# Five weight products in three split float32r terms, in a graph-network kernel on one core

### What is the reference?

```python
x = _layernorm(x + _L0_gnn_ref(x, adj, L0_gnn_W), axis=-1)      # relu([x, adj @ x / deg] @ W.T)
x = _layernorm(x + _L1_gnn_ref(x, adj, ...), axis=-1)           # two hypergraph convs: 256 -> 512, relu, norm, 512 -> 256
x = _layernorm(x + _L2_gnn_ref(x, adj, L2_gnn_W, L2_gnn_b), axis=-1)   # adj @ (x @ W + b) / neighbours
x = _layernorm(x + _L3_gnn_ref(x, adj, L3_gnn_W, L3_gnn_a), axis=-1)   # elu(softmax attention @ (x @ W))
```

### What was edited?

conv2, l2 and l3 become split products as well. ScalarE's copies of their stationary operands out of PSUM become roundings to float32r, VectorE subtracts to get the low parts, and the three weights are rounded and split once at the start. The first norm's scale and shift goes from one VectorE operation to two ScalarE operations. The stage lists of the four compute engines are reordered and some lags change.

```diff
             def conv2_product(g):
-                made(pe, sh_kept, g)
+                r = g % 2
+                made(pe, sh_split, g)
                 freed(pe, y_ready["l1b"], g, 1)
-                product(bank_conv2, sh_t[:, g % 2], w2_centred, HT, conv2_done)
+                if g == 0:
+                    pe.wait_ge(w2_split, 1)
+                split_product(bank_conv2[:, 0:F], [chunk(sh_hi[:, r], c) for c in range(HT)],
+                              [chunk(sh_lo[:, r], c) for c in range(HT)], w2_hi, w2_lo, conv2_done)
...
             def step(s):
-                stage_begun(l0_project, s, 1)
                 stage(l3_aggregate, s, 5)
-                stage(l2_aggregate, s, 4)
+                stage(l2_aggregate, s, 3)
                 stage(adjacency, s, 0)
+                stage(conv2_aggregate, s, 2)
+                stage(l2_product, s, 3)
                 stage(l3_product, s, 5)
-                stage(l2_product, s, 4)
-                stage(conv2_aggregate, s, 3)
-                stage(conv1_aggregate, s, 2)
-                stage(l0_aggregate, s, 1)
-                stage(conv2_product, s, 3)
-                stage(l3_sources, s, 4)
-                stage(conv1_product, s, 2)
-                if s == 2:
+                stage(conv1_aggregate, s, 1)
+                stage(conv2_product, s, 2)
+                stage(conv1_product, s, 1)
+                if s == 1:
                     constant_rows()
+                stage_begun(l0_project, s, 0)
+                stage(l3_sources, s, 3)
+                stage(l0_aggregate, s, 0)
...
-            def keep_sh(g):
+            def round_sh(g):
                 made(act, sh_done, g)
                 freed(act, conv2_done, g)
-                act.activation(sh_t[:, g % 2], bank_sh[:], ACT.Copy).then_inc(sh_kept, 1)
+                act.activation(sh_hi[:, g % 2], bank_sh[:], ACT.Copy).then_inc(sh_rounded, 1)
...
+            def l0_norm(g):
+                made(act, shift_std_ready["l0"], g)
+                freed(act, sx_done, g)
+                freed(act, base_ready, g)
+                scale_shift(g, "l0", x1[:, g % 2])
...
-            def l0_norm(g):
-                made(dve, rstd_ready["l0"], g)
-                freed(dve, sx_done, g)
-                freed(dve, base_ready, g)
-                norm_apply("l0", x1[:, g % 2], mean_shift["l0"][:, g % 2, 0:1], g)
...
+            def split_sh(g):
+                r = g % 2
+                made(dve, sh_rounded, g)
+                freed(dve, conv2_done, g)
+                dve.tensor_tensor(sh_lo[:, r], bank_sh[:], sh_hi[:, r].bitcast(F32),
+                                  ALU.subtract).then_inc(sh_split, 1)
...
+            def split_ax(g):
+                r = g % 2
+                made(dve, ax_rounded, g)
+                freed(dve, l2_done, g)
+                dve.tensor_tensor(ax_lo[:, r], bank_agg[:, 0:KT * P], ax_hi[:, r].bitcast(F32),
+                                  ALU.subtract).then_inc(ax_split, 1)
...
             def step(s):
-                stage(power, s, 5, "l2")
-                stage(power, s, 8, "l3")
+                stage(power, s, 4, "l2")
+                stage(power, s, 3, "l1b")
+                stage(power, s, 7, "l3")
+                stage(power, s, 2, "l1a")
+                stage(power, s, 1, "l0")
+                stage_group_begun(scale_edges, s, -1)
+                stage_group_begun(scale_group, s, 0)
                 stage_begun(split_xt, s, 0)
-                stage(power, s, 4, "l1b")
-                stage(power, s, 2, "l0")
-                stage_group_begun(scale_edges, s, -1)
-                stage_group_begun(scale_group, s, 1)
-                stage(power, s, 3, "l1a")
-                stage(add_eps, s, 4, "l2")
+                stage(add_eps, s, 3, "l2")
```

More of the change, by code:

```diff
@@ L49, in build @@
         w2_centred = sb("w2_centred", [P, HT, F])
+        w2_hi = sb("w2_hi", [P, HT, F], F32R)
+        w2_lo = sb("w2_lo", [P, HT, F], F32R)
         wl2 = sb("wl2", [P, KT, F])
         wl3 = sb("wl3", [P, KT, F])
+        wl2_hi = sb("wl2_hi", [P, KT, F], F32R)
+        wl2_lo = sb("wl2_lo", [P, KT, F], F32R)
+        wl3_hi = sb("wl3_hi", [P, KT, F], F32R)
+        wl3_lo = sb("wl3_lo", [P, KT, F], F32R)
         wl3_t = sb("wl3_t", [P, KT, F])
@@ L102, in build @@
         s_scaled = sb("s_scaled", [P, 2, P])
-        sh_t = sb("sh_t", [P, 2, HT * P])
+        sh_hi = sb("sh_hi", [P, 2, HT * P], F32R)
+        sh_lo = sb("sh_lo", [P, 2, HT * P], F32R)
         bias_row = sb("bias_row", [P, 2, F])
@@ L108, in build @@
         x2_b = sb("x2_b", [P, 2, F])
-        ax_t = sb("ax_t", [P, 2, KT * P])
+        ax_hi = sb("ax_hi", [P, 2, KT * P], F32R)
+        ax_lo = sb("ax_lo", [P, 2, KT * P], F32R)
         y2 = sb("y2", [P, 2, F])
@@ L120, in build @@
         att_t = sb("att_t", [P, 2, P])
-        ax3_t = sb("ax3_t", [P, 2, KT * P])
+        ax3_hi = sb("ax3_hi", [P, 2, KT * P], F32R)
+        ax3_lo = sb("ax3_lo", [P, 2, KT * P], F32R)
         exp_h = sb("exp_h", [P, 2, F])
@@ L136, in build @@
         squares = {n: sb(f"squares_{n}", [P, 2, WIDTH[n]]) for n in ACT_NORMS}
-        shift_std = sb("shift_std", [P, 2])
+        SCALED = ("l0", "l3")
+        shift_std = {n: sb(f"shift_std_{n}", [P, 2]) for n in SCALED}
         rstd = {n: sb(f"rstd_{n}", [P, 2]) for n in NORMS}
@@ L205, in build @@
         sh_done = sem("sh_done")
-        sh_kept = sem("sh_kept")
+        sh_rounded = sem("sh_rounded")
+        sh_split = sem("sh_split")
+        w2_rounded = sem("w2_rounded")
+        w2_split = sem("w2_split")
         conv2_done = sem("conv2_done")
@@ L211, in build @@
         ax_done = sem("ax_done")
-        ax_kept = sem("ax_kept")
+        ax_rounded = sem("ax_rounded")
+        ax_split = sem("ax_split")
         l2_done = sem("l2_done")
@@ L222, in build @@
         ax3_done = sem("ax3_done")
-        ax3_kept = sem("ax3_kept")
+        ax3_rounded = sem("ax3_rounded")
+        ax3_split = sem("ax3_split")
+        wl_rounded = sem("wl_rounded")
+        wl_split = sem("wl_split")
         l3_done = sem("l3_done")
@@ L232, in build @@
         means_ready = {n: sem(f"means_{n}_ready") for n in ACT_NORMS}
-        shift_std_ready = sem("shift_std_ready")
+        shift_std_ready = {n: sem(f"shift_std_{n}_ready") for n in SCALED}
         normed = {n: sem(f"normed_{n}") for n in NORMS}
@@ L404, in adjacency @@
                 group_made(pe, w_col_ready, g)
[L405 removed]
+                bank_free(g, adj_kept, e_att_ready, -4)
                 pe.matmul(bank_adj[:, 0:P + 2], h_t[:, i, j], s_rhs[:, i, j],
@@ L438, in aggregate @@
                 mm.then_inc(ready, 1)
[L440 to L444, removed]
             def conv1_aggregate(g):
                 made(pe, normed["l0"], g)
-                bank_free(g, z_split, ax_kept, -2)
+                bank_free(g, z_split, ax_split, -2)
                 made(pe, adj_kept, g)
@@ L462, in conv2_aggregate @@
                 made(pe, normed["l1a"], g)
-                freed(pe, sh_kept, g, 1)
+                freed(pe, sh_split, g, 1)
                 if g == 0:
@@ L468, in conv2_product @@
             def conv2_product(g):
-                made(pe, sh_kept, g)
+                r = g % 2
+                made(pe, sh_split, g)
                 freed(pe, y_ready["l1b"], g, 1)
-                product(bank_conv2, sh_t[:, g % 2], w2_centred, HT, conv2_done)
+                if g == 0:
+                    pe.wait_ge(w2_split, 1)
+                split_product(bank_conv2[:, 0:F], [chunk(sh_hi[:, r], c) for c in range(HT)],
+                              [chunk(sh_lo[:, r], c) for c in range(HT)], w2_hi, w2_lo, conv2_done)
             def l2_aggregate(g):
                 made(pe, normed["l1b"], g)
-                bank_free(g, ax_kept, z_split, 1)
+                bank_free(g, ax_split, z_split, 1)
                 aggregate(bank_agg, x2[:, g % 2], an_t[:, g // GROUP % 2, g % GROUP], KT, ax_done)
             def l2_product(g):
-                made(pe, ax_kept, g)
-                bank_free(g, y_ready["l2"], ax3_kept, -1)
-                product(bank_l2, ax_t[:, g % 2], wl2, KT, l2_done)
+                made(pe, ax_split, g)
+                bank_free(g, y_ready["l2"], ax3_split, -2)
+                if g == 0:
+                    pe.wait_ge(wl_split, 2)
+                r = g % 2
+                split_product(bank_l2[:, 0:F], [chunk(ax_hi[:, r], c) for c in range(KT)],
+                              [chunk(ax_lo[:, r], c) for c in range(KT)], wl2_hi, wl2_lo, l2_done)
             def l3_sources(g):
                 made(pe, wh1_ready, g)
-                bank_free(g, e_att_ready, adj_kept, 4)
+                bank_free(g, e_att_ready, adj_kept, 3)
                 pe.transpose(bank_adj[:, 0:P], wh[:, g % 2, 0:1].to_broadcast([P, P]),
@@ L490, in l3_aggregate @@
                 made(pe, att_ready, g)
-                bank_free(g, ax3_kept, y_ready["l2"], 0)
+                bank_free(g, ax3_split, y_ready["l2"], 1)
```

(158 more changed lines are left out.)

33 lines of the change are left out of this document (3 added, 30 removed).

### Where does the old version spend its time?

One profiled execution on the slowest core, in us unless ns is written; L12 is line 12 of the kernel. 1 busy time (PEld: TensorE's weight loads), 2 busy tenths in 40 slices (PEclk: granted clock), 3 DMA queues, 4 the chain that ended last, 5 costly groups with the idle time before them and its releaser, 6 DMA issues.

```text
span 673.8 us, 15026 instructions
## 1 busy us (share of the span) xinstructions
PE 640.9 (95%) x3420; PEld 518.0 (77%) x3420; DVE 592.5 (88%) x2485; ACT 461.3 (68%) x1492; POOL 293.5 (44%) x483
## 2 busy tenths in 40 slices
PE   5999999999999999999999999999999999999972
PEld 3778878878788877878888877877888788888751
DVE  4689999999999989999999999999999999998863
ACT  3356767767776767767776777777767777777753
POOL 2244434544444444544545444454544434453221
PEclk9999999999999999999999999999999999999995
DMA  8220301112030211202122120211213021200001
GB/s 296 83 95 2 85 28 48 63 48 95 1 107 36 80 64 47 95 1 80 64 57 85 45 98 1 80 63 49 95 29 114 1 79 64 80 1 32 1 1 63
DMA packets 18087, 41.44 MB, mean 61 GB/s; under 512 B 4304, under 2 KB 4816, under 8 KB 18000
## 3 DMA queue, kind: packets, MB, share of 16 engines
q1 hardware_dynamic: 18000, 40.48, 18.1%
HBM read 32.05 MB, written 8.42 MB: 60 GB/s over the span
## 4 chain that ended last, share of the span: by engine, by line
PE 87%; DVE 6%; issue 4%; POOL 1%; ACT 1%; DMA 1%; DVEq 0%; SPq 0%; POOLq 0%; ACTq 0%
PE bank_conv L442 17%; PE bank_l L442 16%; PE bank_sh L436 9%; PE bank_agg L436 8%; PE bank_l L413 6%; PE bank_l L431 4%; PE bank_l L436 4%; PE bank_conv L413 4%; PE bank_l L414 4%; PE bank_l L416 4%; PE bank_conv L416 4%; PE bank_conv L414 4%; PE bank_adj L406 2%; PE bank_adj L486 1%; DVE x L690 1%
## 5 line engine op out<-in xcount | busy, mean ns | idle before, releaser
L442 PE MATMUL bank_l<-wl,ax_t 128*128 128x256 f32 x512 | 130.7, 397 | 1.2 <-ACT ax_t L580 0.7
L442 PE MATMUL bank_conv<-w_centred,sh_t 128*128 128x256 f32 x512 | 125.7, 388 | 0.9 <-ACT sh_t L575 0.9
L1021 POOL TENSOR_TENSOR rstd_l<-var_eps_l,minus_half 128x1 f32<-128x1 f32 x192 | 108.7, 575 | 14.8 <-ACT squares_l L614 9.7
L442 PEld LDWEIGHTS bank_conv<-w_centred,sh_t 128*128 128x128 f32 x512 | 92.0, 189 | 24.1 <-ACT sh_t L575 14.2
L442 PEld LDWEIGHTS bank_l<-wl,ax_t 128*128 128x128 f32 x512 | 87.4, 190 | 23.4 <-ACT ax_t L580 15.4
L1046 POOL TENSOR_TENSOR xt_lo<-xt_in,xt_hi 128x256 fp32r<-128x256 f32 x64 | 47.9, 749 | 116.3 <-ACT xt_hi L551 116.3
L1014 POOL TENSOR_TENSOR var_eps_l<-mean_var_l,eps_col 128x1 f32<-128x1 f32 x64 | 19.2, 299 | 135.8 <-DVE mean_var_l L673 135.8
L575 ACT ACTIVATE sh_t<-bank_sh 128x512 f32<-128x512 f32 x64 | 38.2, 597 | 57.0 <-PE bank_sh L436 57.0
L436 PEld LDWEIGHTS bank_sh<-s_scaled,h 128*128 128x128 f32 x512 | 63.6, 191 | 14.6 <-DVE s_scaled L838 12.0
L1021 POOL TENSOR_TENSOR rstd_l1a<-var_eps_l1a,minus_half 128x1 f32<-128x1 f32 x64 | 42.1, 657 | 70.3 <-ACT squares_l1a L614 69.4
L436 PE MATMUL bank_sh<-s_scaled,h 128*128 128x128 f32 x512 | 70.5, 281 | 2.1 <-DVE w_centred L725 1.0
(11 more groups left out here) (109 smaller groups left out, 1681.0 us busy)
## 6 DMA issues: line engine op xcount, KB each, us to landing
x_in<-in_x_nodes SPq DMA_DIRECT2D x16, 512.0 KB, 4.3
out_x<-out_st SPq DMA_DIRECT2D x16, 512.0 KB, 4.8
xt_in<-in_x_feats SPq DMA_DIRECT2D x15, 512.0 KB, 3.3
a_in<-in_adj_rows SPq DMA_DIRECT2D x16, 256.0 KB, 2.7
at_in<-in_adj_cols SPq DMA_DIRECT2D x16, 256.0 KB, 2.9
deg_row<-degrees_dram SPq DMA_DIRECT2D x15, 256.0 KB, 3.9
w_raw<-in_w_t SPq DMA_DIRECT2D x2, 512.0 KB, 6.4
w_raw<-in_w_t SPq DMA_DIRECT2D x2, 256.0 KB, 3.3
```

The lines of the kernel that those rows point to most:

```text
L442: mm = pe.matmul(psum[:, 0:F], chunk(stationary, c), w[:, c], start=(c == 0), stop=(c == n - 1))
L1021: pool.tensor_tensor(rstd[n][:, r:r + 1], var_eps[n][:, r:r + 1], minus_half[:], ALU.pow).then_inc(rstd_ready[n], 1)
```

### What were the times without the change?

| | before |
|---|---|
| median of 3 runs | 678.36 us (677.0 to 679.38) |
| profiled execution, its time | 675.69 us |
| its span in the profile | 673.8 us |
| TensorE matmul busy | 640.9 us (95%), 3420 instructions |
| TensorE weight loads busy | 518.0 us (77%) |
| VectorE busy | 592.5 us (88%), 2485 |
| ScalarE busy | 461.3 us (68%), 1492 |
| GpSimd busy | 293.5 us (44%), 483 |
| chain of work that ended last | TensorE 87%, VectorE 6%, issue 4% |

### What was predicted before the run?

The prediction took VectorE to become the bound: about 9.95 us per graph, 0.14 more, about 9 us over 64 graphs, fill and drain unchanged. 678 + 9 = 687, stated as 686 us, range 660 to 706 us.

### What happened to the run time?

Run time went up by 8.1%.

The changed kernel takes 733.25 us (median of 4 runs, 732.25 to 734.11); the kernel before took 678.19 us on the same chip. The ratio is 1.0811, 95% interval 1.0787 to 1.0835: slower by 55 us.

A forecast was written before the change was run, and what follows sets the result against it.

The forecast's parts named there:

- TensorE's products get shorter by 0.95 us per graph: TensorE: split products for conv2, l2 and l3 cut its work per graph by about 0.95 us, to near 8.8.
- the gain would be idle time: TensorE: VectorE becomes the bound at 9.73 us busy per graph, and TensorE's gain beyond that is idle time.
- VectorE's work comes to 9.73 us per graph: VectorE: 9.02 us busy, plus 1.33 for three subtractions, less 0.62 for the first norm's apply, per graph.
- The slow case beside GpSimd may only move: VectorE: first norm's apply, 1.50 us beside GpSimd's group scaling every fourth graph; the slowdown may move to another operation.
- A quarter of today's 0.79 us of waits stays, so a graph takes 9.95 us: VectorE's waits per graph: about a quarter of 0.79 us kept; a graph takes about 9.95 us, 0.14 more.
- Fill and drain unchanged: Kernel's start and end: no change in time, so only the steady part adds to the 678 us.
- 8 us for the steady part: Steady stretch: 0.14 us more per graph over 64 graphs, put at about 9 us before settling on 686.
- The rival of the forecast: New order hides VectorE's waits, slow case gone: 9.55 us per graph, kernel 662 us; chance of faster 0.36.

### Why was the prediction wrong?

The main cause of the 55 us is that the change shortens TensorE's products and pays with VectorE, whose list becomes the bound; a smaller one is that the new order starts late. Between the two profiled executions, 56.6 us apart, 40.88 us lie in the steady stretch and 15.65 us before the first graph's last sum. Three runs show that VectorE is the bound: with the three splits alone, put into the old order, the kernel took 762.0 us against 677.9 us; with 50 us of TensorE's busy time taken out of the changed kernel it took the same 733.2 us; and with the first norm put back on VectorE it took 772.5 us. In that order these runs also give the parts: the splits +84 us, the new order another +10.5 us, the first norm's move to ScalarE -39 us. The parts are not independent: the new order and the norm's move without the splits cost 30 us, and the splits on top of them 26 us.

Point by point:

- *TensorE's products get shorter by 0.95 us per graph.* The direction was right, the size too large. conv2's float32 product was taken at 1.96 us, which runs to the modelled end of its last matmul; from start to start it took 1.80 us, its twelve terms 1.45 us, as estimated. l2 and l3 together took 1.86 us before (312.31 to 314.17 us) and 1.70 us in the changed kernel (408.26 to 409.96 us), waits included. TensorE's busy time per graph did not fall: 9.90 us, before 9.80 us. This miss did not decide the time, as the run with 50 us less of TensorE shows. It was rightly said that the gain would be idle time once VectorE is the bound.
- *VectorE's work comes to 9.73 us per graph.* Right: 9.78 us, from 603.45 of 650 us and 10.53 us per graph; 9.86 us from 100 to 600 us, with the start left out.
- *The slow case beside GpSimd may only move.* It did: the operation on dn averages 539 ns, where it took 160 ns before, because it now often runs beside GpSimd's 1.04 us scaling or its 0.72 us subtraction.
- *A quarter of today's 0.79 us of waits stays, so a graph takes 9.95 us.* This step failed. VectorE waited 0.75 us per graph (0.67 us from 100 to 600 us), and a graph took 10.53 us. The forecast took waits for something that goes away when an engine becomes the bound. At least 0.23 us were gaps behind VectorE's own results, in chains of small dependent operations that stand in the program whatever the bound is; that alone is more than the quarter. The other waits stayed as well, whatever the order: VectorE waited 0.9 us per graph with the splits in the old order (459.62 of 500 us busy, 11.19 us per graph) and 0.6 us in the new order with the first norm back on VectorE (473.36 of 500 us, 11.20 us). Part of them are waits for ScalarE's rounding, TensorE's l0 and ScalarE's exp (4.9, 4.0 and 2.5 us from 100 to 600 us); why the rest stays is not shown. Below VectorE's list lies a second limit. With the order and the norm's move but without the three splits, VectorE busy only 505.63 of 600 us, a graph still took 10.11 us and the kernel 707.7 us. In the changed kernel without the subtractions a graph took 9.78 us, along a ring from conv1's bias over VectorE's source weight, TensorE's aggregations and ScalarE's rounding and first norm back to conv1, which goes round once per graph; with the source weight put ahead of conv1's bias, and the bias 0.35 us later, it took 10.06 us. So the kernel has two limits close to each other: putting the first norm back on VectorE, 0.62 us of its time by the trace of before, cost 0.61 us per graph, while taking conv2's subtraction off gave back 19 us of 40.
- *Fill and drain unchanged.* The drain was (6.04 us, before 5.97 us), the fill was not, and this part failed too. The first graph's last sum came 15.65 us later. By the trace that is because TensorE's new list has conv1 of the first graph and the constant rows ahead of the second graph's projection, which starts at 29.58 us where it started at 13.53 us; no run put the projection back. The order with the norm's move, without the splits, put the sum 13.8 us later, the splits alone in the old order 5.6 us.

The forecast of 686 us held 8 us for the steady part and nothing for the start. The steady part cost 40.88 us and the start 15.65 us: 686 - 8 + 41 + 16 = 735, against 733 measured. The rival of the forecast, in which the new order hides VectorE's waits and the kernel takes 662 us, had the order wrong: it hid next to none, 0.75 us against 0.79 us.

### What carries over to other kernels?

Before a busy engine is given more work, split its idle time by what ended it: gaps behind its own results stay when it becomes the bound (here 0.23 us per graph before and after), and waits for other engines need not shrink either. Price a new order of stages by the chain that must go round once per step and by the first graphs, not by busy times: here the order and the first norm's move cost 30 us together, although VectorE got less to do. When two engines are as close as these (594.72 and 551.52 of 600 us busy), work moved from the one to the other is worth at most the gap between them; the part of this change that paid, 39 us, was the one that took work off VectorE onto an engine with room.

### What was not expected of the hardware?

Operations on two columns, 0.16 us each, became 0.99 and 0.58 us when they met a GpSimd operation, so a small operation loses what is left of GpSimd's, as a large one does: before, the first norm's 0.41 us became 1.50 us. VectorE's operations that read PSUM and one SBUF tile did not: conv2's subtraction averages 686 ns, also where GpSimd's 1.56 us scaling of a group ran beside it (0.69 us at 399.11 us). From 100 to 600 us the operation on dn alone cost (539 - 160) x 24 = 9 us more than at its length before; with the two operations beside it (dn_max and dn_rowsum) it was 15 us, about as much as the first norm's slow case in the kernel before, 13 us.
